# A six-round loop written out in the programs of VectorE and ScalarE, kept in TensorE's (graph layer with layer norms, one core)

### Which function is being tuned?

```python
h = layer_norm(x, gamma, beta)
summed = segment_sum(h[src], dst, num_segments=n)
cnt = segment_sum(ones, dst, num_segments=n)
mean = summed / maximum(cnt, 1.0)[:, None]
out = relu(mean @ W_l.T + b_l + h @ W_r.T)
return layernorm(x + (out + x))
```

### What was edited?

`run_rounds` gets a flag. With it false, no loop is emitted, and rounds 16 to 93 are written out with constants like the others. VectorE and ScalarE pass false, TensorE passes true. The work, its order on each engine, and all semaphore values stay as they are.

```diff
-def run_rounds(eng, last, body):
+def run_rounds(eng, last, body, looped):
-    loops = max(LOOP_TO - LOOP_FROM, 0) // BODY
+    loops = (LOOP_TO - LOOP_FROM) // BODY if looped else 0
     for at in range(FIRST, LOOP_FROM):
         body(at, None)
-    with eng.Fori(0, loops) as reg:
-        for u in range(BODY):
-            body(LOOP_FROM + u, reg)
+    if looped:
+        with eng.Fori(0, loops) as reg:
+            for u in range(BODY):
+                body(LOOP_FROM + u, reg)
     for at in range(LOOP_FROM + BODY * loops, last):
         body(at, None)
...
-                run_rounds(dve, LAST, one_round)
+                run_rounds(dve, LAST, one_round, False)
...
-                run_rounds(act, LAST, one_round)
+                run_rounds(act, LAST, one_round, False)
...
-                run_rounds(pe, LAST, one_round)
+                run_rounds(pe, LAST, one_round, True)
```

### Where does the old version spend its time?

One profiled execution on the slowest core, in us unless ns is written; L12 is line 12 of the kernel. 1 busy time (PEld: TensorE's weight loads), 2 busy tenths in 40 slices (PEclk: granted clock), 3 DMA queues, 4 the chain that ended last, 5 costly groups with the idle time before them and its releaser, 6 DMA issues.

```text
span 1855.5 us, 34787 instructions
## 1 busy us (share of the span) xinstructions
PE 1721.0 (93%) x8524; PEld 1428.4 (77%) x8524; DVE 1670.5 (90%) x4729; ACT 1297.6 (70%) x2195; POOL 1077.5 (58%) x1209
## 2 busy tenths in 40 slices
PE   4799999999999999999999999999999999999964
PEld 3688888877878787887878788787878778788743
DVE  4789999989989898998989899998989899899965
ACT  2587777767767677776777777776767678677732
POOL 0467667766767676666666666666667642222242
PEclk9899999999999999999999999999999999999987
DMA  4388778887878787777878788787877877677541
GB/s 140 94 265 254 255 250 241 243 236 232 251 219 236 236 242 229 237 233 238 243 222 251 223 247 248 216 252 207 254 226 233 237 246 244 211 249 246 204 143 60
DMA packets 151049, 417.30 MB, mean 225 GB/s; under 512 B 48227, under 2 KB 48852, under 8 KB 150894
## 3 DMA queue, kind: packets, MB, share of 16 engines
q1 hardware_dynamic: 102126, 312.24, 54.0%
q0 software_dynamic: 48768, 103.63, 20.9%
HBM read 186.59 MB, written 233.42 MB: 226 GB/s over the span
## 4 chain that ended last, share of the span: by engine, by line
PE 76%; DVE 12%; issue 8%; ACT 2%; DMA 1%; DVEq 1%; SPq 0%; POOLq 0%; ACTq 0%
PE pR L1109 9%; PE pT L1165 9%; PE pR L1110 9%; PE pR L1113 9%; PE pL L1109 7%; PE pL L1110 7%; PE pL L1113 7%; PE pA L1193 5%; PE pA L1109 4%; PE pA L1110 4%; PE pA L1113 4%; DVE z_T_lo L660 2%; DVE y_rows L645 2%; DVE xst_bn L656 1%; DVE z_src L761 1%
## 5 line engine op out<-in xcount | busy, mean ns | idle before, releaser
L459 POOL DMA_INDIRECT dense_edges<-rec_stage x504 | 606.2, 1203 | 206.8 <-issue 115.6
L960 ACT ACTIVATE z_rows<-x_rows,xst_rs_nm 128x511 f32<-128x511 f32 x392 | 296.8, 805 | 132.2 <-DVE xst_rs_nm L627 132.2
L1109 PE MATMUL pR<-ws_hi,z_T_hi 128*128 128x512 f32 x784 | 323.1, 412 | 0.0
L1109 PE MATMUL pL<-ws_hi,z_T_hi 128*128 128x512 f32 x784 | 318.2, 406 | 0.0
L1110 PE MATMUL pR<-ws_lo,z_T_hi 128*128 128x512 f32 x784 | 310.3, 396 | 0.0
L656 DVE BATCH_NORM_STATS2 xst_bn<-x_rows 128x6 f32<-128x512 f32 x392 | 264.3, 674 | 51.0 <-issue 51.0
L1110 PE MATMUL pL<-ws_lo,z_T_hi 128*128 128x512 f32 x784 | 309.8, 395 | 0.0
L960 ACT ACTIVATE out_rows<-y_rows,yst_rs_nm 128x512 f32<-128x512 f32 x392 | 296.3, 805 | 0.0
L651 DVE BATCH_NORM_STATS2 yst_bn<-y_rows 128x6 f32<-128x512 f32 x392 | 270.1, 689 | 6.8
L976 ACT ACTIVATE z_T_hi<-pT 128x1024 fp32r<-128x1024 f32 x196 | 201.2, 1026 | 101.4 <-PE pT L1165 93.8
L471 POOL DMA_INDIRECT dst_rows<-in_x,edge_idx x102 | 102.7, 1007 | 265.4 <-DVE ya_rows L781 251.8
(11 more groups left out here) (137 smaller groups left out, 3274.2 us busy)
## 6 DMA issues: line engine op xcount, KB each, us to landing
pass_b_sums<-sums SPq DMA_DIRECT2D x196, 514.0 KB
x_rows<-in_x SPq DMA_DIRECT2D x196, 512.0 KB, 4.9
result<-out_rows SPq DMA_DIRECT2D x196, 512.0 KB
dense_edges<-rec_stage POOLq DMA_INDIRECT x504
edge_idx<-dense_edges SPq DMA_DIRECT2D x102, 1.5 KB
src_rows<-in_x,edge_idx POOLq DMA_INDIRECT x102, 5.7
dst_rows<-in_x,edge_idx POOLq DMA_INDIRECT x102, 3.9
dst_sums<-pass_b_sums,edge_idx POOLq DMA_INDIRECT x102, 4.2
```

Of the source, the lines that this page charges most:

```text
L459: pool.indirect_dma_start(out=dense[:, :], out_offset=bass.IndirectOffsetOnAxis(ap=STG[:, u, j, 3:4], axis=0), in_=STG[:, u, j, 0:3], in_o ...
L960: return a.activation(to, rows, ACT.Identity, bias=st[4][:, slot, t:t + 1], scale=st[3][:, slot, t:t + 1])
L1109: m_.matmul(bank, chunk(hi, k), w_hi[:, k, :], start=start and k == 0, stop=False)
```

### How fast was the old version?

| what | value |
|---|---|
| time, median of 3 runs | 1858.78 us (1857.04 to 1859.94) |
| profiled execution | 1857.18 us, span 1855.5 us |
| PE busy | 1721.0 us, 93% |
| DVE busy | 1670.5 us, 90% |
| ACT busy | 1297.6 us, 70% |
| chain that ended last | PE 76%, DVE 12%, issue 8% |
| 200 to 303 us, where all programs are still written out | no wait of PE listed; DVE's longest wait 0.3 us |
| 530 to 630 us, inside the loop | PE busy 99.49 us, DVE 92.95 us |

### What did the forecast say?

The prediction took TensorE to bound the looped rounds, with VectorE's stalls at the returns on the path. Stalls of 51 us plus lower clock of 23 us made 74 us saved, for 1785 us, between 1775 and 1802.

### Did it help?

Run time went down by 3.4%.

| what | before | after |
|---|---|---|
| time, median of 4 runs | 1857.91 us | 1795.54 us |
| profiled execution, span | 1857.18 us, 1855.5 us | 1793.88 us, 1792.2 us |
| ratio of the times, 95% interval | | 0.9663, 0.9646 to 0.968 |
| DVE busy | 1670.5 us, 90% | 1663.3 us, 93% |
| rounds 16 to 93 on TensorE | 1383.13 us, 17.73 a round | 1318.04 us, 16.90 a round |

A forecast was written before the change was run, and what follows sets the result against it.

The forecast's parts named there:

- The stall at VectorE's returns: At each of the loop's 12 returns VectorE stands still 4.25 us, fetching its program anew; removing this saves 51.0 us.
- The lower clock behind each wait: TensorE leaves each wait at its lower clock, costing 1.9 us a return, 23 us in all.
- VectorE follows with some 7% to spare: In the looped rounds, away from returns, TensorE is busy without a gap and VectorE has some 7% slack.
- TensorE's own jump hides a cost: Milder miss: TensorE's kept jump, hidden under the wait, surfaces with about 2 us a return, for 1809 us; no own chance.
- Written-out code is fetched more slowly: Strongest rival: over the long written-out rounds a 4.25 us stall returns about once a pass; 1859 us, no difference given 0.03.

### Why was the prediction right, and where a step missed?

**The stall at VectorE's returns: right, and the main cause.** The prediction took the 12 idle stretches of VectorE, 51.0 us without a releaser, as the price of the loop's jump, paid by TensorE too, since TensorE had no slack. They are gone, and TensorE's waits in those rounds, 51.9 us, with them. This is the main cause of the fall from 1857.91 to 1795.54 us. With only VectorE's rounds written out and ScalarE's loop kept, the time was 1795.52 us. With VectorE's loop kept in passes of 12 rounds, and so 5 returns in place of 12, it was 1826.18 us, with five stalls of 3.9 to 4.9 us. There 72 of the 78 rounds kept the register arithmetic of their waits, so it isn't what the loop cost. And at the end of VectorE's loop in the kernel before, where the same branch isn't taken, VectorE went on after 0.05 us, against 3.9 to 4.4 us where it is.

**The lower clock behind each wait: right, slightly larger.** It was put at 23 us, and 25.9 us were found: the 12 rounds behind a return are 77.8 us longer than 16.71 us each, and TensorE was idle for 51.9 us of that. In the clock records of the same trace TensorE worked for 48.5 us at half the clock behind these 12 waits; half of that, an estimate of 24 us, is what the clock cost, and the remaining 2 us stay unexplained. One return of the kernel before, in stretches (column ahead of the DMA share: granted clock):

```profile
837.20:841.40 4.20, 4.20 (x23) 1.00 0.93 304
841.40:847.80 6.40, 2.12 (x10) 1.00 0.39 75
847.82:848.50 0.68, 0.68 (x6) 1.00 1.09 424
848.60:851.90 3.30, 3.30 (x15) 0.50 0.83 219
852.00:943.60 91.60, 91.60 (x463) 1.00 0.84 245
```

TensorE works for 2.12 of 6.40 us and waits for the rest. When it comes back, the granted clock is still full (2.4 GHz) for 0.7 us, then half (1.2 GHz) for some 3.3 us, and full again for the rest of the pass. The Trainium skill, "TensorE: Matmul & The Clock Gate", Part 1: The HAM clock gate, names these two rates and says that an idle engine drops to the lower one. The trace agrees, with 1.00 and 0.50 here, the 0.50 behind a wait of 4.30 us.

**"VectorE follows with some 7% to spare": wrong, and it took back 14.6 us.** This was the step that failed. The 7% was read from a stretch (530 to 630 us, VectorE busy 92.95 us) that held one of VectorE's own stalls. In the next 100 us VectorE was busy for 96.76 us, and the rest is mostly small gaps between its instructions. VectorE's own pace was 16.91 us a round in the loop and is 16.84 us written out, against TensorE's 16.71 us. The trace before showed it in two places. Ahead of the loop, where all programs were written out, the last three rounds (13 to 15) took 16.83 to 16.85 us, with VectorE busy for 48.92 of 50.40 us, 97%, and with TensorE's eight differences at 1.03 us (columns of the first line: PE, PEld, DVE, ACT, POOL, granted clock, DMA share, GB/s; the second is from the chain):

```profile
256.40:306.80 50.40, 50.40 (x256) 41.73 (x255) 48.92 (x142) 38.48 (x66) 35.14 (x40) 1.00 0.84 248
```

```profile
263.09 1.03 PE pA L1193 x8
```

That is the length of a round and of the differences that the kernel after shows, though no wait of TensorE is listed there. And within a pass, the time from VectorE's index conversion to TensorE's transpose of the destinations shrank by 0.2 us a round, from 0.78 us to nothing. Each stall put the two engines back in step, so that TensorE seemed to bound the rounds between. With the stalls gone, VectorE sets the pace: 14.6 us over 78 rounds. Shortening VectorE's statistics of the loaded rows to half the columns brought every round to 16.71 us and the time to 1779.07 us. This is why the forecast, 1785 us, was about 10 us too low: waits and clock together gave 77.8 us, 4 us more than the 74 us counted for the two, while VectorE's pace took 14.6 us where it had cost 1.9 us before, and the last rounds took 1.5 us more.

Some 4.6 us of the 14.6 us come from 15 single rounds of 17.05 to 17.2 us, in a pattern that repeats after 16 rounds. VectorE has 15 gaps of 0.2 to 0.3 us in these written-out rounds. They appear with ScalarE's loop kept as well, and cost nothing with VectorE's work shortened. Each is followed, 0.7 to 1.8 us after it ends, by an 8 KB packet of the queue that carries instructions, which has one packet in about 14 us. So they go with a fetch of instructions, by their timing; no run varied it.

**TensorE's own jump hides a cost: rightly left out of the sum.** With VectorE's work shortened TensorE went through its 12 returns at 16.71 us a round, without a gap.

**Written-out code is fetched more slowly: didn't happen.** No stall of 4 us came back in VectorE's 78 written-out rounds; what may remain of it is within the 4.6 us above.

### What carries over to other kernels?

A wait of several microseconds with no releaser, once a pass of a loop, on an engine whose successor has no slack, is worth its full length on the path, and more where TensorE's clock falls behind it (here 51.9 us of waits brought some 24 us of lower clock). Writing out only the program that stalls was enough here; the loops of ScalarE and TensorE cost nothing. Before counting on slack, take a busy share from a stretch without the stall, and compare the engines' own pace by how the lag between them drifts from round to round: the gain ends where the second engine's pace begins.

### What did the runs show of the hardware?

On ScalarE a loop's return cost nothing with a short body and a stall with a long one: with 240 trace records to a pass it went on 0.2 us after its branch, with 467 it stalled for about 4 us beyond the work it had in hand. Where between the two the step lies wasn't tried. VectorE stalled for 3.9 to 4.9 us with 506 records and with 985 alike. TensorE with some 510 matmuls and as many weight loads to a pass didn't stall.

The trace's DMA records agree with a fetch of the program. In the kernel before, VectorE's branch at 837.21 us is followed by an 8 KB packet of the queue that carries instructions at 839.55 us, which took 0.43 us, and VectorE goes on at 841.37 us. The same holds at all 12 returns: a packet starts 2.0 to 2.6 us after the branch, and VectorE goes on 1.4 to 1.6 us after it has landed. Other engines share this queue and a packet doesn't name its engine, so the link is by time. Another instruction queue, with 16 KB packets, is silent from 393.8 to 1633.8 us in the kernel after, in which TensorE alone has a loop. So this queue is TensorE's, and its loop isn't fetched again.

The Trainium skill, "Runtime: NRT & Kernel Launch", Instruction fetch mechanics, says that a taken branch to a target outside the pages at hand forces a fetch before execution goes on, and gives TensorE an instruction memory of 2048 instructions against 512 of most engines. The traces agree that a taken branch can stall (about 4 us here) and that TensorE's much longer pass runs on without one. But ScalarE's pass of 467 records, fewer than 512, stalled each time; records aren't the same as instructions, so the limit itself isn't shown.
